# Small class tables first on a queue of their own, x and the T block in quarter chunks, and all T units ahead of the decoder pieces

### What is the reference?

```python
# layer 0, per batch b
U = (mu @ W_dec + b_dec).reshape(B, 513, 30)          # W_dec: 256 x 15390, 15.7 MB
param = einsum('bik,kj->bij', U, V)                    # V: 30 x 512
x = x + (einsum('bsd,bde->bse', x, param[:, :-1]) + param[:, -1:])

# layer 1
h = ln(x, pw_g[path], pw_b[path])                      # 500 classes
h = ln(h, cp_g[comp], cp_b[comp])                      # 5 classes
t = ln(x, tm_g[comp], tm_b[comp])                      # 5 classes
m, n, r = (x + mlp_ln(state_i)[:, None, :] for i in mem, noi, res)
s = ln(x, ms_g[mask], ms_b[mask])                      # 3 classes
cat = concat(w[0]*h, w[1]*t, w[2]*m, w[3]*n, w[4]*r, w[5]*s)   # w = softmax(aw)
x = x + mlp_ln(cat)                                    # int_W1: 3072 x 512, int_W2: 512 x 512
```

### What does the change do?

The rows of the class tables and of their one-hots are packed on 16 neighbouring rows (high rows 0 to 7, low rows 8 to 15) that are loaded whole, so nothing is cleared; the low part is made on all 16 rows with a column that is -1 on low rows. The small constants leave `csta` for a tile `csts`, and this tile, the class ids and the table of the first 512 columns are loaded from ScalarE's DMA queue. xT and the T block come in four chunks of 256 KB each, with a semaphore per chunk, and the rest of the tables between them; the S block moves ahead of decoder piece 0. TensorE does the four T units before decoder piece 0, and the S units in rounds 0 to 3; warm-up matmuls number 5, 1 and 2 instead of 4, 1 and 3. The low part of the first unit's operand is made on VectorE; the copy of xT for the embedding moves from round 6 to round 3, class rows B to rounds 4 and 5.

```diff
@@ -41,6 +41,7 @@
 WH, WT, WM, WN, WR, WS = range(6)
 NCOMP, NSCALE = 5, 3
 CLASSES = NCOMP + NSCALE
+TWICE = 2 * CLASSES
 
 MPIECES = 8
 PIECES = 2 * MPIECES
...
@@ -155,13 +153,13 @@
         Uf = sb("Uf", [P, KC, RANK])
         at_x0 = cursor[0]
         x0 = sb("x0", [P, TILES, D])
-        tab = sb_at(at_x0, "tab", [2 * Q, 3 * D])
+        tab = sb_at(at_x0, "tab", [TWICE, 3 * D])
         idx_oh = sb_at(at_x0 + 3 * ROW, "idx_oh", [P, NTOK], I32)
         at_tabr = cursor[0]
-        tabr = sb("tabr", [2 * Q, 3 * D], F32R)
+        tabr = sb("tabr", [TWICE, 3 * D], F32R)
         gbc, bebc = (sb_at(at_tabr + i * ROW, n, [P, D]) for i, n in enumerate(("gbc", "bebc")))
         b2_raw = sb_at(at_tabr + 2 * ROW, "b2_raw", [2 * Q, D])
-        cpb = sb("cpb", [2 * Q, D], F32R)
+        cpb = sb("cpb", [TWICE, D], F32R)
         at_pw = cursor[0]
         pw01 = sb("pw01", [P, 2, 2 * D])
         pw2 = sb_at(at_ur + 5 * ROW, "pw2", [P, 2 * D])
...
@@ -320,34 +319,23 @@
                 for n, chunks in enumerate(piece_parts(j)):
                     load(sp, dec_end_in if n else ring_in[j % SLOTS], (piece(j)[:, chunks, :], d["W_dec"][j][:, chunks, :]))
 
-            def load_half(half):
-                chunks = slice(half * KC // 2, (half + 1) * KC // 2)
-                return ((sp, xT_in[half], (xT[:, chunks, :], d["xT"][:, chunks, :])),
-                        (sp, t_in[half], (raw_ts[T_][:, chunks, :], d["W1T"][:, chunks, :])))
-
-            first_x, first_t = load_half(0)
-            load(*first_x)
+            def load_chunk(c):
+                load(sp, xT_in[c], (xT[:, c, :], d["xT"][:, c, :]))
+                load(sp, t_in[c], (raw_ts[T_][:, c, :], d["W1T"][:, c, :]))
+
+            load_chunk(0)
+            load_chunk(1)
+            load(sp, late_tab_in, (tab[:, D:3 * D], d["tab"][:, D:3 * D]))
             load(sp, csta_in, (csta[:, :], d["csta"]))
-            load(*first_t)
-
-            sp.wait_ge(idx_zeroed, 1)
-            load(sp, idx_in, *[(idx_oh[q * Q:q * Q + CLASSES, :], d["idx_oh"][q * Q:q * Q + CLASSES]) for q in range(2)])
-            sp.wait_ge(tab_zeroed, 1)
-            load(sp, tab_in, (tab[0:CLASSES, :], d["tab"]), (tab[Q:Q + CLASSES, :], d["tab"]))
-            for more in load_half(1):
-                load(*more)
-            sp.wait_ge(sel_zeroed, 1)
-            load(sp, sel_in, (sel[0:CLASSES, :, :], d["sel"]))
-            sp.wait_ge(cpb_zeroed, 1)
-            load(sp, cpb_in, *[(cpb_raw[q * Q:q * Q + CLASSES, :], d["cp_b"]) for q in range(2)])
+            load_chunk(2)
+            load_chunk(3)
+            load(sp, late_tab_in, (sel[0:TWICE, :, :], d["sel"]), (cpb_raw[:, :], d["cp_b"]))
+            load(sp, s_in, (raw_ts[S_][:, :, :], d["W1S"]))
             load_piece(0)
-            load(sp, V_in, (Vraw[0:Q, :], d["V"][0:Q]),
-                 (idx_oh[3 * Q:3 * Q + 2 * CLASSES, :], d["idx_oh"][3 * Q:3 * Q + 2 * CLASSES]))
+            load(sp, V_in, (Vraw[0:Q, :], d["V"][0:Q]), (idx_oh[3 * Q:P, :], d["idx_oh"][3 * Q:P]))
             sp.wait_ge(zeroed, 6)
             load(sp, b1_in, (rest[CLASSES:CLASSES + 1, :], d["int_b1"]))
-            load_piece(1)
-            load(sp, s_in, (raw_ts[S_][:, :, :], d["W1S"]))
-            for j in range(2, PIECES):
+            for j in range(1, PIECES):
                 load_piece(j)
             load(sp, cstb_in, (cstb[:, :], d["cstb"]))
             load(sp, V_in, (Vraw[Q:3 * Q, :], d["V"][Q:3 * Q]), (idxp[:, :], d["idxp"]))
@@ -396,6 +384,9 @@
         @block.scalar
         def _(act):
 
+            load(act, idx_in, (idx_oh[0:TWICE, :], d["idx_oh"][0:TWICE]))
+            load(act, csts_in, (csts[:, :], d["csts"]))
+            load(act, tab_in, (tab[:, 0:D], d["tab"][:, 0:D]))
             act.wait_ge(max_ready, 1)
             nc.scalar.activation(wexp[:, :], aw, ACT.Exp, bias=sc[:, 0:1], accum_out=sc[:, 1:2]).then_inc(exp_ready, 1)
 
@@ -408,8 +399,8 @@
                 act.wait_ge(done, copied[done])
                 nc.scalar.nop(nofuse=True).then_inc(drain_of(name), 1)
 
-            def block_high(blk, src, got, n, raw, done, half):
-                chunks = slice(half * KC // 2, (half + 1) * KC // 2)
+            def block_high(blk, src, got, n, raw, done, half=None, chunk=None):
+                chunks = slice(chunk, chunk + 1) if half is None else slice(half * KC // 2, (half + 1) * KC // 2)
                 act.wait_ge(got, n)
                 nc.scalar.activation(W1[:, blk, HI, chunks, :], raw[:, chunks, :], ACT.Copy,
                                      scale=wsm[:, src:src + 1]).then_inc(done, 1)
@@ -430,28 +421,28 @@
                 nc.scalar.activation(wx[:, c, :], mnr[:, c, 0, :], ACT.Copy, scale=wsm[:, WM:WM + 1]).then_inc(wx_m[c], 1)
 
             act.wait_ge(w_ready, 1)
+            for c in range(KC):
+                block_high(T_, WT, t_in[c], 16, raw_ts[T_], t_hi, chunk=c)
+                op_high(c)
+            copy_job("maskA", mask[:, 0, :], mask_ready)
+            copy_job("maskB", mask[:, 1, :], mask_ready)
+            op_high(4)
             for half in range(2):
-                block_high(T_, WT, t_in[half], 16, raw_ts[T_], t_hi, half)
-                op_high(half)
+                block_high(S_, WS, s_in, 16, raw_ts[S_], s_hi, half)
+            op_high(5)
             for m in range(MPIECES):
-                if m + 2 < UNITS:
-                    op_high(m + 2)
-                if m == 0:
-                    copy_job("maskA", mask[:, 0, :], mask_ready)
-                    copy_job("maskB", mask[:, 1, :], mask_ready)
-                if m == MPIECES - 2:
-                    act.wait_ge(op_used, UNITS)
-                    nc.scalar.activation(xop[:, HI, :, :], xT[:, :, :], ACT.Copy).then_inc(xop_hi, 1)
+                if m < 2:
+                    op_high(m + 6)
                 for t in GAINS_AT.get(m, ()):
                     copy_job(f"CP{t}", cpg[:, t, :], cpg_ready)
                 evacuate(m)
-                if m == 0:
-                    for half in range(2):
-                        block_high(S_, WS, s_in, 16, raw_ts[S_], s_hi, half)
                 if m == 2:
                     act.wait_ge(lset_ready, 4)
                     nc.scalar.activation(lop[:, :, HI, :, :], lset[:, :, :, :], ACT.Copy).then_inc(lop_hi, 1)
                 if m == 3:
+                    act.wait_ge(op_used, UNITS)
+                    nc.scalar.activation(xop[:, HI, :, :], xT[:, :, :], ACT.Copy).then_inc(xop_hi, 1)
+                if m == 4:
                     copy_job("VA", VAB[:, 0, :], vab_ready)
                 if m % 2 == 1 and m < MPIECES - 1:
                     to_features(act, m // 2)
@@ -638,8 +629,11 @@
             def unit_product(u):
 
                 src, c = unit(u)
-                blk, lo_ready = (T_, t_lo) if src == 0 else (S_, s_lo)
-                pe.wait_ge(lo_ready, c // (KC // 2) + 1)
+                blk = (T_, S_)[src]
+                if src == 0:
+                    pe.wait_ge(t_lo, c + 1)
+                else:
+                    pe.wait_ge(s_lo, c // (KC // 2) + 1)
                 pe.wait_ge(op_lo, u + 1)
                 for t in range(TILES):
                     part_of = [ops[:, u % 4, v, t * P:(t + 1) * P] for v in (HI, LO)]
@@ -693,25 +687,30 @@
                                  stop=True).then_inc(job_ready, 1)
 
 
-            pe.wait_ge(zeroed, 3)
-            warm_up(4)
-            pe.wait_ge(csta_in, 16)
+            pe.wait_ge(zeroed, 1)
+            warm_up(5)
             pe.wait_ge(ohr_ready, 1)
             pe.wait_ge(tabr_ready, 2)
             gain(0)
             gain(1)
             warm_up(1)
             gain(2)
-            warm_up(3)
+            warm_up(2)
             unit_product(0)
+            gain(3)
+            unit_product(1)
+            gain(4)
+            unit_product(2)
+            masks()
+            gain(5)
+            unit_product(3)
+            pe.wait_ge(csta_in, 16)
 
             for m in range(MPIECES):
-                if m + 3 < UNITS:
-                    gain(m + 3)
-                if m + 1 < UNITS:
-                    unit_product(m + 1)
-                if m == 0:
-                    masks()
+                if m < 2:
+                    gain(m + 6)
+                if m < 4:
+                    unit_product(m + 4)
                 decode(2 * m)
 
                 for t in GAINS_AT.get(m, ()):
@@ -724,10 +723,11 @@
                     transpose("VcT", Vc, Q)
                 if m == 3:
                     class_rows_a()
-                if m == 5:
+                if m == 4:
                     VB = claim("VB")
                     class_rows_b(0)
-            class_rows_b(1)
+                if m == 5:
+                    class_rows_b(1)
 
             def embed(half, chunks):
 
@@ -942,10 +942,9 @@
 
         @block.gpsimd
         def _(pool):
-            nc.gpsimd.memset(sel[:, :, :], 0.0).then_inc(sel_zeroed, 1)
```

(124 more changed lines are left out.)

### What does the profiler show before the change?

One profiled execution on the slowest core, in us unless ns is written; L12 is line 12 of the kernel. 1 busy time (PEld: TensorE's weight loads), 2 busy tenths in 40 slices (PEclk: granted clock), 3 DMA queues, 4 the chain that ended last, 5 costly groups with the idle time before them and its releaser, 6 DMA issues.

```text
span 157.4 us, 1926 instructions; the slowest of 8 cores (152.1 to 157.4 us)
## 1 busy us (share of the span) xinstructions
PE 137.1 (87%) x650; PEld 83.9 (53%) x650; DVE 83.5 (53%) x151; ACT 55.8 (35%) x87; POOL 60.6 (39%) x74
## 2 busy tenths in 40 slices
PE   6706999998999999999689499799999969999970
PEld 3202566536446566649335377487346247777760
DVE  5017967399050100316896866953446443356883
ACT  3005401741533121263530852792319311423200
POOL 4000930053050330074738651784100799502551
PEclk9975599999999999999999969969999996999998
DMA  5899999999999999264999999999100000000033
GB/s 120 170 220 386 349 337 345 334 353 328 349 349 356 336 291 318 101 200 144 318 288 303 333 345 351 327 346 310 71 0 0 0 0 0 2 4 0 14 130 122
DMA packets 8257, 34.05 MB, mean 216 GB/s; under 512 B 1604, under 2 KB 2124, under 8 KB 7480
## 3 DMA queue, kind: packets, MB, share of 16 engines
q1 hardware_dynamic: 7132, 31.53, 61.0%
q0 software_dynamic: 576, 2.10, 4.6%
q10 hardware_dynamic: 540, 0.31, 0.6%
HBM read 32.80 MB, written 1.05 MB: 215 GB/s over the span
## 4 chain that ended last, share of the span: by engine, by line
PE 60%; DMA 18%; DVE 10%; SPq 4%; issue 3%; ACT 2%; POOL 1%; DVEq 1%; POOLq 0%
PE bank L604 18%; DMA x<-in_x 12%; PE bank L677 8%; DMA tab<-in_tab 5%; PE bank L646 5%; PE bank L647 4%; PE bank L648 4%; SPq L274 3%; PE bank L627 3%; PE bank L832 3%; PE bank L833 3%; PE bank L635 2%; PE bank L867 2%; PE bank L793 2%; DVE h L1242 2%
## 5 line engine op out<-in xcount | busy, mean ns | idle before, releaser
L996 POOL TENSOR_TENSOR ops<-tt,ops 128x512 fp32r<-128x512 f32 x8 | 13.5, 1685 | 42.3 <-ACT ops L421 42.3
L604 PE MATMUL bank<-W,xop 128*128 128x512 f32 x48 | 15.3, 479 | 2.1 <-DVE W L1275 2.1
L677 PE MATMUL bank<-ring,csta 128*32 128x480 f32 x128 | 14.9, 573 | 0.0
L604 PEld LDWEIGHTS bank<-W,xop 128*128 128x128 f32 x48 | 10.7, 229 | 5.6 <-DVE W L1275 2.5
L646 PE MATMUL bank<-W,ops 128*128 128x512 f32 x32 | 13.5, 420 | 0.0
L647 PE MATMUL bank<-W,ops 128*128 128x512 f32 x32 | 12.5, 391 | 0.0
L604 PE MATMUL bank<-W,zop 128*128 128x512 f32 (+1 forms) x60 | 12.5, 357 | 0.0
L648 PE MATMUL bank<-W,ops 128*128 128x512 f32 x32 | 12.5, 389 | 0.0
L627 PE MATMUL bank<-hidT 128*128 128x384 f32 x16 | 10.8, 845 | 1.5 <-POOL hidT L948 1.5
L965 POOL TENSOR_SCALAR ve<-mv 128x1 f32<-128x1 f32 x12 | 2.6, 213 | 22.6 <-DVE mv L1216 20.8
L1180 DVE TENSOR_TENSOR Ust<-Uf,cstb 128x120 f32<-128x120 f32 x4 | 1.5, 385 | 18.1 <-DMA cstb<-in_cstb 13.7
(11 more groups left out here) (162 smaller groups left out, 256.6 us busy)
## 6 DMA issues: line engine op xcount, KB each, us to landing
ring<-in_W_dec SPq DMA_DIRECT2D x15, 960.0 KB, 11.2
mnr<-in_mnr SPq DMA_DIRECT2D x4, 768.0 KB, 7.2
xT<-in_xT SPq DMA_DIRECT2D x2, 512.0 KB, 6.8
raw<-in_W1T SPq DMA_DIRECT2D x2, 512.0 KB, 9.8
raw<-in_W1S SPq DMA_DIRECT2D x1, 1024.0 KB, 13.9
x<-in_x SPq DMA_DIRECT2D x4, 256.0 KB, 12.9
ring<-in_W1H SPq DMA_DIRECT2D x1, 1024.0 KB, 20.8
ring<-in_mlp_W SPq DMA_DIRECT2D x1, 1024.0 KB, 23.6
```

The costliest lines, as they stand in the source:

```text
L604: last = nc.tensor.matmul(dst[:, :], op(a, c), w[:, b, c, :], start=start and n == 0, stop=stop and n == len(order) - 1)
L677: last = nc.tensor.matmul(UB[m % 2][c * Q:(c + 1) * Q, 0:BANK], cond[:, k, :], piece(j)[:, c, :], start=(k == 0), stop=(k == 1))
L996: nc.gpsimd.tensor_tensor(ops[:, u % 4, LO, :], tt[:, u % 2, :], ops[:, u % 4, HI, :].bitcast(F32), ALU.subtract).then_inc(op_lo, 1)
```

### How long did it take before?

| what | before |
|---|---|
| time, median of 3 runs | 160.97 us (160.93 to 162.23) |
| span of the profiled execution, slowest core | 157.4 us |
| spans of the 8 cores | 152.1 to 157.4 us |
| TensorE busy | 137.1 us, 87% |
| VectorE, ScalarE, GpSimd busy | 83.5, 55.8, 60.6 us |
| DMA moved | 34.05 MB, mean 216 GB/s |

### What did the forecast say?

The prediction took the kernel as bound first by its small tables, then by TensorE and the weight stream together. It summed 161.0 minus 3.7 to about 157.3 us, range 154.3 to 160.3.

### Did it help?

New time over old: 1.016, so slower.

| what | before | after |
|---|---|---|
| time, median | 161.0 us (6 runs, 160.76 to 162.23) | 164.17 us (6 runs, 162.23 to 171.7) |
| ratio | | 1.016, 95% interval 1.009 to 1.023 |
| ratio on a second chip | | 1.0195, 95% interval 1.008 to 1.031 |
| span of the slowest core | 157.4 us | 160.4 us |
| spans of the 8 cores | 152.1 to 157.4 us, mean 154.8 | 149.7 to 160.4 us, mean 155.9 |

What follows compares the result with a forecast made beforehand.

Steps and rivals of the forecast that it cites:

- The expected first gain near 9.5 us: Start of the kernel: with the tables on their own queue, the first gain comes near 9.5 us instead of 13.2.
- The first unit, forecast near 14 us: TensorE's first T unit starts near 14 us instead of 20, part of the gain at the low clock.
- the six in the prediction's row: Six warm-up matmuls on the chain before the change, after the class table, taking 3.84 us.
- The floor of 63 us for the last piece: Weight stream: 16 decoder pieces (15.7 MB) need 45 us at 347 GB/s, so the last cannot land much before 63 us.
- TensorE's work from the first unit is 53 us, so the last decode ends near 66.5 to 67: First unit to last decode: some 53 us of TensorE work, ending near 66.5 to 67 instead of 69.4, about 3 us gained.
- this way of ending slower: T units precede the first decode; late chunks and half clock fill six slots, pausing the stream 3 us or more: 162.5 us.
- The second gain: Stream after the pieces: memory, noise and resource loads follow directly, not at 66.08 us; x loads land 3 to 4.5 us earlier.
- the end follows the landing of x: End of the kernel: once the last x loads land, 3 to 4.5 us earlier, TensorE is busy to the end.

### Why was the prediction wrong?

**The main cause.** The new order puts all four T units (each 12 matmuls of one chunk of x, scaled by its class gains, with the T block of the weights), the masks, a first S unit and seven of the eight gains, 21 to 25 us of TensorE's time counted from the first gain, ahead of the first decoder piece. The ring holds six pieces. On five of eight cores, called late here (first gain at 10.5 us or later; the other three, early ones, had it by 8.2), the first decode moved from 24.7 to 27.7 us (before) to 34.5 to 37.0 us, SyncE could issue no piece for up to 20 us, and the DMA engines, full all through this stage before, were busy for only 61 to 90% of the time from 36 to 44 us. After that they were full again, at 316 to 328 GB/s, and the last decode came at 70.7 to 72.6 us instead of 69.3 at the latest. That the stream alone holds it there was shown by putting 3 us of TensorE's work (the second half of class rows B) behind the last decode again: the last decode still came at 72.5 us, with TensorE idle for 3.5 us from 64 to 72 us, and the kernel took 163.75 and 164.64 us. The new order alone, with the old sizes and places of the loads, cost 4.1% (3.2 to 5.0%); with the old order and the new loads the kernel took 159.8 to 162.0 us, where the kernel before took 160.3 on the same chip and the changed one 163.6 to 164.4 on another.

**The expected first gain near 9.5 us: not far off in the mean, wrong for what counts.** It came at 8.1 to 12.2 us, mean 10.2. The prediction took the 8.05 us of the table's load for waiting behind x and T on one queue. On a second queue, the first 512 columns of it took 8.06 us on the slowest core: the load started 2.2 us earlier (1.65 instead of 3.87 us), and that was all there. On the early cores the table was in use 5.1 to 5.2 us after its issue, on the late ones 7.5 to 9.2 us after it, and this split is the start of the two kinds of cores; what makes it stays open. The first 12 us moved less than before (172 instead of 195 GB/s in the mean). The first unit, forecast near 14 us, came at 11.4 on early cores and 16.1 to 17.8 on late ones. TensorE's warm-ups (five calls, recorded as ten matmuls; the six in the prediction's row are three calls) end at 6.2 to 7.5 us. On late cores it then did nothing for 3.1 to 5.5 us, and the granted clock was 0.50 from 12 to 16 us, and until about 20 on cores 1, 5 and 7. The Trainium skill (TensorE: Matmul & The Clock Gate, "What's actually happening") says that the throttled state is the default one and that activity releases it; the trace is in keeping with it: early cores, whose gains followed the warm-ups within 2 us, kept 1.00. With fifteen warm-up calls instead of five TensorE was busy until the first gain, and the stretch from there to the first decode took 21.2 us at a clock of 1.00 on core 7, where it had taken 25.2.

**The floor of 63 us for the last piece: it held.** The earliest last decode was at 64.5 us, on a core that never paused, and at 63.7 us when the changed kernel was run again. On two early cores the last decode waited for its piece, which landed at 65.3 and 66.8 us. But an earlier start did not have to reach this floor to be worth little: with the old order and the new loads two cores decoded first at 20.2 and 20.3 us, 4 us before any core of the kernel before, and last at 67.5 and 66.5. TensorE was idle there for 4.2 and 3.5 us from 12 to 36 us, and its granted clock was 0.50 from 24 to 28.

**"TensorE's work from the first unit is 53 us, so the last decode ends near 66.5 to 67": this is the step that failed.** It took the larger of two sums, TensorE's work and the bytes of the stream, as if neither could be held up, and on late cores both came out longer. TensorE's sum started late and ran partly at half clock: from a first unit at 16.1 to 17.8 us, not 14, it took 54 to 57 us to the end of the last decode, not 53, with waits for pieces of 1.0 us at most. By itself it would have put the last decode within about 1 us of where it came. The stream's sum left out the ring: a full ring couples the two, and a late first decode takes time out of the stream that nothing gives back. Core 7 had received 10.8 MB by 44 us (114, 329 and 195 GB/s over 12, 24 and 8 us), the kernel before 13.2 MB on its slowest core (175, 348, 344). Of the 2.4 MB that it lacked, 1.2 are from the 8 us with the pause, 0.7 from a slower first 12 us, and 0.5 from the stretch between. The second part is that core's own: other late cores had 136 to 195 GB/s in the first 12 us and ended within 2 us of it. The prediction never worked out when the first decode would come, although 18 to 20 us of work stood between it and the first unit. It did name this way of ending slower, with 162.5 us, and priced its parts about rightly (units at half clock, a pause of 3 us), but held it for unlikely: the traces show it on five of eight cores. The work ahead of the first decode, 21 us at the full clock and 25 us on late cores, should have been added to the first gain: from the forecast 9.5 us it gives 30.6 to 34.7 us, from the 13.2 us of the slowest core before 34 to 38 us, against 27.2 before.

**The second gain, the memory, noise and resource blocks right behind the pieces: the load moved, the gain did not come.** Its issue went from 66.08 to 62.68 us and the DMA share from 64 to 68 us from 0.27 to 1.01. But the pieces themselves were late. The loads of x are issued only after the last decode, whose rows SyncE gathers first; so the last went out at 80.36 instead of 76.31 us and landed at 100.6 instead of 95.9, in about the same 20 us. That step of the prediction, that the end follows the landing of x, held on the slowest core before and on core 7, with the other sign. It does not hold for every core: core 2 decoded last at 70.7 us and had the same span of 160.4 us, its chain going over the last load of these blocks (issued at 76.97 us, 13.05 us long) instead, with a granted clock of 0.66 from 90 to 100 us.

**Class rows B ahead of the last decodes** cost nothing while the stream ended the stage: with their second half behind the last decode again, it came at 72.5 us all the same. What they would cost without the pause was not run.

**The slowest core.** The prediction summed over one core. Early cores had spans of 149.7 to 151.4 us, under the 155.5 that the forecast of 157.3 us of time comes to as a span (the profiled execution took 162.23 us at a span of 160.4); the metric takes the late ones.

### What carries over to other kernels?

When a stream through a ring ends a stage, count two times: when the bytes can be in, and when the first slot comes free. Work that is moved ahead of the first use of the ring is free only while slots are empty; here six slots of 0.98 MB at some 0.34 MB per us, behind 3.6 MB of other loads, are full at 33 to 34 us on an early core and 37 us on the one with the slowest loads (an estimate: 9.5 MB at the rates of their windows up to 12 and from 12 to 36 us). The cores that decoded first at 28.7 to 30.9 us kept the DMA engines full from 36 to 44 us; those at 31.4 to 34.0 us had a share of 0.84 to 0.95, and with the first decode at 34.3 us and later it was 0.30 to 0.94 (the changed kernel, twice, and the kernels with class rows B put back, with halves and with the new order alone). When two sums end nearly together, as TensorE's work and the stream did here, shortening one of them gives little: 3 us less for TensorE gave nothing. A time that is the slowest of several cores has to be forecast for the core that starts last, not for the mean.

### What did the runs show of the hardware?

- A small load on a queue of its own was not sure to pass the large ones: 32 KB of the table took 8.06 us on ScalarE's queue on core 7, while SyncE's moved x and T, as it did behind them on one queue (two loads of 48 KB, 8.05 us on core 0). On cores 0, 3 and 4 it took 5.1 to 5.2 us.
- The rate of the start is low with the engines busy: 0.79 busy and 114 GB/s over the first 12 us on core 7, and 323 to 329 GB/s at a share of 1.00 from 12 to 36 and from 44 to 64 us. In five profiles with quarter chunks the first 12 us moved 172 to 185 GB/s in the mean of the cores, in three with halves 193 to 197. Why was not tried.
- Neighbouring cores did not start alike. In the changed kernel the pairs 0 and 1, 2 and 3, 4 and 5 each had one early and one late core (spans 151.0 and 158.1, 160.4 and 151.4, 149.7 and 157.6), though 6 and 7 were both late. When core 1 moved only 245 GB/s from 36 to 44 us, core 0 moved 387, and core 4 moved 378 beside core 5 at 187. The Trainium skill (HBM Reference, "Specifications (TRN2)") says that the two cores of a pair share the bandwidth of their memory; the trace is in keeping with it, but no run here had one core of a pair alone.
